# Graph network kernel on one core: two-tensor forms in the message and self stages, accumulating transfers and a ScalarE product in the node stage

**Profile.** One profiled execution on the slowest core, in us unless ns is written; L12 is line 12 of the kernel. 1 busy time (PEld: TensorE's weight loads), 2 busy tenths in 40 slices (PEclk: granted clock), 3 DMA queues, 4 the chain that ended last, 5 costly groups with the idle time before them and its releaser, 6 DMA issues. The chain is left out here.

```text
span 7683.2 us, 113838 instructions
## 1 busy us (share of the span) xinstructions
PE 3085.7 (40%) x14164; PEld 2224.7 (29%) x14164; DVE 4866.2 (63%) x14883; ACT 1224.5 (16%) x3141; POOL 5373.5 (70%) x5181
## 2 busy tenths in 40 slices
PE   6653301111111111111111112138777775788776
PEld 1110001111111111111111111127666664666666
DVE  8966645545445455444554555668888886777798
ACT  0000000000000000000000001224444443444444
POOL 7777777777777777777777777767888887776000
PEclk7655555555555555555555555556666666777787
DMA  4433233333333343343333344544444443554554
GB/s 129 142 98 68 60 64 81 87 76 81 78 85 81 78 85 83 75 85 78 81 85 77 81 91 95 102 97 77 77 78 78 78 77 59 133 135 117 145 142 118
DMA packets 1240097, 697.98 MB, mean 91 GB/s; under 512 B 836746, under 2 KB 1101930, under 8 KB 1239268
## 3 DMA queue, kind: packets, MB, share of 16 engines
q0 software_dynamic: 215680, 193.40, 17.9%
q1 hardware_dynamic: 576559, 340.12, 15.3%
q10 hardware_dynamic: 447478, 161.13, 8.9%
HBM read 409.09 MB, written 304.10 MB: 93 GB/s over the span
## 5 line engine op out<-in xcount | busy, mean ns | idle before, releaser
L689 POOL DMA_INDIRECT got<-run_sums,idx x3528 | 3376.7, 957 | 1096.9 <-issue 1078.6
L1252 DVE TENSOR_TENSOR got<-got,weight 128x256 f32<-128x256 f32 x882 | 376.2, 427 | 1471.8 <-DMA got<-run_sums,idx 1470.4
L1168 DVE SCALAR_TENSOR_TENSOR sums<-sums,same,got 128x64 f32<-128x64 f32 x3528 | 1008.5, 286 | 397.6 <-DVE got L1254 39.4
L1681 PE MATMUL ps<-first_row_t 128*128 128x64 f32 x784 | 270.2, 448 | 1670.4 <-DVE first_row_t L1147 1662.3
L876 ACT ACTIVATE late<-sums,end 128x64 f32<-128x64 f32 x392 | 104.2, 336 | 4924.0 <-DVE sums L1168 4924.0
L1681 PE MATMUL ps<-late,first_row_t 128*128 128x64 f32 x784 | 270.0, 448 | 1299.6 <-DVE first_row_t L1147 1295.9
L758 POOL DMA_INDIRECT aggr_src<-xw,m_add x392 | 652.5, 1665 | 141.4 <-issue 88.5
L1681 PEld LDWEIGHTS ps<-first_row_t 128*128 128x128 f32 x784 | 196.5, 311 | 1744.1 <-DVE first_row_t L1147 1735.8
L1749 PE MATMUL ps<-lo_iota,hi_iota 128*128 128x392 f16 x1568 | 596.0, 389 | 0.0
L1681 PEld LDWEIGHTS ps<-late,first_row_t 128*128 128x128 f32 x784 | 196.4, 311 | 1373.2 <-DVE first_row_t L1147 1369.3
L1765 PEld LDWEIGHTS ps<-mean_h,xw 128*128 128x128 f32 x3136 | 552.4, 239 | 2.1 <-issue 2.0
(11 more groups left out here) (250 smaller groups left out, 7535.3 us busy)
## 6 DMA issues: line engine op xcount, KB each, us to landing
run_sums<-sums SPq DMA_DIRECT2D x882, 128.0 KB, 2.3
got<-run_sums,idx POOLq DMA_INDIRECT x3528
step_dst<-dst_vals ACTq DMA_DIRECT2D x392, 64.0 KB
late<-dst_vals ACTq DMA_DIRECT2D x392, 64.0 KB
dst_x<-step_sum ACTq DMA_DIRECT2D x784, 32.0 KB
aggr_src<-zeros ACTq DMA_DIRECT2D x28, 896.0 KB
totals<-xw SPq DMA_DIRECT2D x196, 128.0 KB, 2.2
src_x<-got SPq DMA_DIRECT2D x14, 896.0 KB, 3.8
```

The lines of the kernel that those rows point to most:

```text
L689: pool.indirect_dma_start(got[b][:, t, :], None, table, OFF(ap=idx[b][:, t:t + 1], axis=0)).then_inc(gathered[b][t // CH], 16)
L1168: V.scalar_tensor_tensor(sums[b][:, t, :], prev, same[:, ds(g * U + t, 1)], rows_s[:, t - c * CH, :], ALU.mult, ALU.add).then_inc(scanned, 1)
L1252: V.tensor_tensor(rows_c, rows_c, bc(step_weight[:, at], D), ALU.mult).then_inc(scaled, 1)
L1681: M(ps_step[h % 2], step_hot[h % 2], step_x[h], start=True, stop=True).then_inc(step_mm, 1)
```

**Old kernel.**

| | us |
|---|---|
| median of 3 runs | 7696.87 |
| lowest, highest | 7691.26, 7699.68 |
| profiled execution, its own time | 7685.0 |
| its span in the profile | 7683.2 |
| VectorE busy | 4866.2 (63%) |
| GpSimd busy | 5373.5 (70%) |
| ScalarE busy | 1224.5 (16%) |
| TensorE matmul busy | 3085.7 (40%) |

**Task.**

```python
def layernorm(x, g, b):                       # eps 1e-6 inside the MLPs, 1e-5 for the rows
    m = mean(x); v = mean(square(x - m))
    return (x - m) * rsqrt(v + eps) * g + b

def mlp(x, layers):                           # two layers: in -> 128 -> 64
    for W, b, g, beta in layers:
        x = layernorm(relu(x @ W + b), g, beta)
    return x

# propagation, ten steps: h = 0.9 * segment_sum(h[src] * weight, dst) + 0.1 * x
x = row_layernorm(x + propagate(x))           # 50000 rows of 64, float32
messages = mlp(concat(x[s], edge_attr))       # 50000 edges, both directions: message stage
aggr = segment_sum(messages, r)
h = mlp(x)                                    # self stage
y = mlp((1 + eps) * h + aggr)                 # node stage
out = row_layernorm(x + y)
```

**Patch.** In the message and self stages, the row mean is multiplied by 1/64 as a 128x8 operation of its own, and the centring is a subtraction of two tensors; before, one operation with a scalar and two tensors did both. The factor 1.1 on the residual input goes out of the stages: the last step of the propagation leaves its sums divided by 1.1, and the epsilon of the row deviation is divided by 1.21. In the node stage, the inputs (both halves of the aggregate and the self output) are summed by accumulating transfers with one VectorE addition left, the last bias is added to the residual rows by an accumulating transfer from a repeated row, and the last product with one over the deviation becomes eight ScalarE copies with a scale per partition.

```diff
+LAST_SHARE = (1.0 - ALPHA) / (1.0 + ALPHA)
...
+            def add_inputs(r, b):
+                if live(r, NROUNDS):
+                    pool.wait_ge(self_loaded[b], 16 * ((NROUNDS + 1 - b) // 2) + 8 * (r - b + 2))
+                    passed()
+                    pool.dma_start(e_agg[b], agg_g[1][:, nodes(r), :], accum_op=ALU.add).then_inc(e_added[b], 16)
+                    pool.wait_ge(e_added[b], 16 * (r - b + 1))
+                    passed()
+                    pool.dma_start(e_agg[b], self_g[:, nodes(r), :], accum_op=ALU.add).then_inc(e_added[b], 16)
+                y = r - 3
+                if live(y, NROUNDS):
+                    pool.wait_ge(e_x1_loaded[1 - b], 8 * (y - (1 - b) + 2))
+                    passed()
+                    pool.dma_start(e_x1[1 - b], rows(beta1["node"][:, :], NS * Q), accum_op=ALU.add).then_inc(e_gathered[1 - b], 16)
...
             def row_centre(at, rows_y, outs):
                 dve.wait_ge(ln_step, LN * (at - 1) + 2)
-                V.scalar_tensor_tensor(outs, bc(y_mn, D), -1.0 / D, rows_y, ALU.mult, ALU.add).then_inc(ln_step, 1)
+                V.tensor_tensor(y_mn, y_mn, mean_d[:, 0:1].to_broadcast([P, NS * Q]), ALU.mult).then_inc(ln_step, 1)
+                dve.wait_ge(ln_step, LN * (at - 1) + 3)
+                V.tensor_tensor(outs, rows_y, bc(y_mn, D), ALU.subtract).then_inc(ln_step, 1)
...
                     V.tensor_reduce(mn, u[b], AX.X, ALU.add).then_inc(mean_sum, NS)
+                    if net is not NODE:
+                        dve.wait_ge(mean_sum, 2 * n - NS)
+                        V.tensor_tensor(mn, mn, mean_d[:, 0:1].to_broadcast([P, NS * Q]), ALU.mult).then_inc(mean_sum, NS)
...
+                    else:
+                        dve.wait_ge(mean_sum, 2 * n)
+                        V.tensor_tensor(u[b], u[b], bc(mn, D), ALU.subtract).then_inc(centred, NS)
...
-                    V.scalar_tensor_tensor(x_in[b][:, 0:Q, :], m_xs[b], 1.0 + ALPHA, x_in[b][:, 0:Q, :], ALU.mult, ALU.add)
+                    V.tensor_tensor(x_in[b][:, 0:Q, :], m_xs[b], x_in[b][:, 0:Q, :], ALU.add)
                     dve.wait_ge(tot_step, Q * (r + 1))
-                    V.scalar_tensor_tensor(x_in[b][:, Q:2 * Q, :], x_in[b][:, Q:2 * Q, :], 1.0 + ALPHA, m_tot[b],
-                                           ALU.mult, ALU.add).then_inc(ln_step, 1)
+                    V.tensor_tensor(x_in[b][:, Q:2 * Q, :], x_in[b][:, Q:2 * Q, :], m_tot[b], ALU.add).then_inc(ln_step, 1)
...
-                    V.scalar_tensor_tensor(e_x[b], e_agg[b], 1.0 + ALPHA, e_got[b][:, :, 0:D], ALU.mult, ALU.add).then_inc(ln_step, 1)
+                    V.tensor_tensor(e_x[b], e_agg[b], e_got[b][:, :, 0:D], ALU.add).then_inc(ln_step, 1)
...
-                    V.tensor_tensor(e_sum[b], e_sum[b], e_agg[b], ALU.add).then_inc(e_step, 1)
...
-                    V.tensor_tensor(e_x[b], e_sum[b], e_self[b], ALU.add).then_inc(e_step, 1)
+                    V.tensor_tensor(e_x[b], e_sum[b], e_agg[b], ALU.add).then_inc(e_step, 1)
...
             # VectorE, node_round
                 add_c0(NODE, r - 2, b)
-                bias(NODE, r - 3, e_y[o])
                 final_rs(r - 4)
                 residual(r - 3, o)
                 u_sums(NODE, r - 2, b)
                 final_sums(r - 3, o)
                 u_centre(NODE, r - 2, b)
                 final_centre(r - 3, o)
-                final_norm(r - 4, b)
...
             # ScalarE
+            def final_norm(y, b):
+                if live(y, NROUNDS):
+                    act.wait_ge(f_norm, 2 * y + 2)
+                    if later(y, 2):
+                        act.wait_ge(out_freed, y - 1)
+                    for q in range(NS * Q):
+                        ins = nc.scalar.activation(e_out[b][:, q, :], e_y[b][:, q, :], ACT.Copy, scale=f_rs_t[:, q:q + 1])
+                    ins.then_inc(masked, 1)
...
                 u_squares(NODE, r - 2, b)
+                final_norm(r - 4, b)
                 final_squares(r - 3, 1 - b)
```

More of the change, by code:

```diff
@@ L191, in build_program @@
         eps_out = sb("eps_out", [P, 1])
+        eps_row = sb("eps_row", [P, 1])
+        mean_d = sb("mean_d", [P, 1])
         zeros = sb("zeros", [P, D])
@@ L227, in build_program @@
         used[0] = 0
-        e_sum, e_self, e_x1, e_sq, e_out = ([carve(NS * Q, D) for _ in range(2)] for _ in range(5))
+        e_sum, e_x1, e_sq, e_out = ([carve(NS * Q, D) for _ in range(2)] for _ in range(4))
         used[0] = max(used[0], for_messages)
@@ L310, in build_program @@
         LAST = 1
-        LN = 6
+        LN = 7
         def rounds(eng, total, lead, tail, body, start=0):
@@ L522, in msg_round @@
                     if later(r, 2):
-                        sp.wait_ge(ln_step, LN * (r - 2) + 3)
+                        sp.wait_ge(ln_step, LN * (r - 2) + 4)
                     sp.dma_start(m_run[b], run_g[LAST][:, at[0], :]).then_inc(m_rows[b], 16)
@@ L587, in node_round @@
                     if later(r, 2):
-                        sp.wait_ge(e_step, 2 * (r - 1))
+                        sp.wait_ge(e_step, r - 1)
                     sp.dma_start(e_agg[b], agg_g[0][:, nodes(r), :]).then_inc(self_loaded[b], 16)
-                    for t, a in ((e_sum, nsum_g), (e_self, self_g)):
-                        sp.dma_start(t[b], a[:, nodes(r), :]).then_inc(e_loaded[b], 16)
+                    sp.dma_start(e_sum[b], nsum_g[:, nodes(r), :]).then_inc(e_loaded[b], 16)
                 y = r - 3
@@ L598, in node_round @@
                 if live(y, NROUNDS):
-                    sp.wait_ge(f_norm, 3 * (y + 1))
+                    sp.wait_ge(masked, CHUNKS * GROUPS + y + 1)
                     for p0, p1 in ((0, 112), (112, FULL)):
@@ L743, in msg_round @@
                     if later(r, 2):
-                        pool.wait_ge(ln_step, LN * (r - 2) + 3)
+                        pool.wait_ge(ln_step, LN * (r - 2) + 4)
                     passed()
@@ L781, in _ @@
             rounds(pool, NROUNDS, LEAD_N, 0, self_gathers)
[L783 to L788, removed]
+            def add_inputs(r, b):
[11 more added lines that the diff above has]
+                    pool.dma_start(e_x1[1 - b], rows(beta1["node"][:, :], NS * Q), accum_op=ALU.add).then_inc(e_gathered[1 - b], 16)
+            rounds(pool, NROUNDS, LEAD_N, 3, add_inputs)
         @program.scalar
@@ L878, in row_squares @@
             def row_squares(at, rows_y):
[L879 to L884, removed]
                 act.wait_ge(ln_step, LN * (at - 1) + 4)
@@ L887, in row_dev @@
                     act.wait_ge(ln_step, LN * (at - 2) + 5)
-                nc.scalar.activation(y_sd, y_v, ACT.Sqrt, bias=eps_out[:, 0:1], scale=1.0 / D).then_inc(ln_act, 1)
+                nc.scalar.activation(y_sq, rows_y, ACT.Square).then_inc(ln_act, 1)
+            def row_dev(at):
+                act.wait_ge(ln_step, LN * (at - 1) + 5)
+                if later(at, 2):
+                    act.wait_ge(ln_step, LN * (at - 2) + 6)
+                nc.scalar.activation(y_sd, y_v, ACT.Sqrt, bias=eps_row[:, 0:1], scale=1.0 / D).then_inc(ln_act, 1)
             def transposed_rows(net, x):
@@ L987, in final_squares @@
                     if later(y, 2):
-                        act.wait_ge(f_norm, 3 * (y - 2) + 1)
+                        act.wait_ge(f_norm, 2 * (y - 2) + 1)
                     nc.scalar.activation(e_sq[b], e_y[b], ACT.Square).then_inc(f_sq, 1)
@@ L992, in final_dev @@
                 if live(y, NROUNDS):
-                    act.wait_ge(f_norm, 3 * y + 1)
+                    act.wait_ge(f_norm, 2 * y + 1)
                     if later(y, 1):
-                        act.wait_ge(f_norm, 3 * (y - 1) + 2)
+                        act.wait_ge(f_norm, 2 * (y - 1) + 2)
                     nc.scalar.activation(f_sd_t, f_v2, ACT.Sqrt, bias=eps_out[:, 0:1], scale=1.0 / D).then_inc(f_sd, 1)
+            def final_norm(y, b):
[6 more added lines that the diff above has]
+                    ins.then_inc(masked, 1)
             def node_round(r, b):
@@ L1060, in graph @@
                 link(V.tensor_tensor(same_next[:, :], dst_f[:, 0:T], dst_f[:, 1:T + 1], ALU.is_equal))
-                link(V.tensor_scalar(end9[:, :], same_next[:, :], -(1.0 - ALPHA), 1.0 - ALPHA, ALU.mult, ALU.add))
+                link(V.tensor_scalar(end9[:, :], same_next[:, :], -LAST_SHARE, LAST_SHARE, ALU.mult, ALU.add))
                 link(V.tensor_tensor(scratch[:, :], dst_f[:, 0:T], dst_f[:, T - 1:T].to_broadcast([P, T]), ALU.is_equal))
@@ L1187, in carries @@
                     dve.wait_ge(carry_added, 16 * s)
-                share = 1.0 - ALPHA if isinstance(s, int) and s == K_STEPS - 1 else 1.0
+                share = LAST_SHARE if isinstance(s, int) and s == K_STEPS - 1 else 1.0
                 V.tensor_scalar(carry[:, :], ps[0][:, 0:D], share, None, ALU.mult).then_inc(carry_ready, 1)
@@ L1323, in row_scale @@
             def row_scale(at, rows_y):
-                dve.wait_ge(ln_step, LN * (at - 1) + 5)
```

(37 more changed lines are left out.)

**After the run.** New time over old: 1.0137, so slower.

| | before | after |
|---|---|---|
| median, us | 7698.27 (4 runs) | 7803.25 (4 runs) |
| lowest, highest | 7691.26, 7700.06 | 7792.85, 7810.46 |
| ratio, 95% interval | | 1.0137, 1.0119 to 1.0155 |
| profiled execution: its time, its span | 7685.0, 7683.2 | 7792.85, 7791.2 |

A forecast was written before the change was run, and what follows sets the result against it. The prediction took VectorE and ScalarE to bound each other in the message, self and node stages. Its sum was 7697 + 66 (small products) + 39 (node stage) - 5 (GpSimd issues) = about 7797 us, range 7730 to 7860.

The forecast's parts named there:

- Two-tensor forms take nothing off VectorE: Message and self stages: a 128x512 scalar_tensor_tensor and a tensor_tensor both run about 0.69 us, so nothing is saved.
- The small products cost 0.45 us a round: Message and self stages: two 128x8 products ahead of the centring delay it 0.45 us a round, +66 us over 147 rounds.
- The bias off VectorE saves nothing: Node stage: removing the bias operation from VectorE gains nothing, since L1573 waits for ScalarE until 7307.18 either way.
- The copies hold ScalarE ahead of the mean squares: Node stage: eight scaled copies, 2.1 us, run on ScalarE before the mean squares on which VectorE's L1332 waits.
- the 4.4: Node stage: forecast stretch from centring L1365 to L1332, 0.85 + 0.54 + 2.1 + 0.54 + 0.4 = 4.4 us, 1.3 us longer.
- The give-back: Node stage: earlier inputs return perhaps 0.4 us a round of the 1.3 us by which the stretch grows.
- about 0.8: Node stage: net growth of about 0.8 us a round, +39 us over 49 rounds.
- The accumulating transfers stay hidden in the rounds: Node stage: accumulating transfers, issued rounds ahead, should stay hidden despite small bias packets on a DMA share near 0.54.
- About 5 us back where the stages meet: Where stages meet: GpSimd issues, shorter without three-operand forms, may return about 5 us.

**Why the prediction was right, and where its terms were off.**

**The main cause.** The changed kernel took 1.0137 times as long (7803.25 against 7698.27 us; 7797 was forecast). The cause has two parts, each shown by runs. First, in the message and self stages two 128x8 products a round now stand on VectorE ahead of the centring, on which the rest of the round hangs. The kernel before with the message and self part alone took 82 us more than without; with the two products then left out it took 7687.28 us, against 7685.6 for the kernel before. Second, in the node stage eight copies on ScalarE stand ahead of values that VectorE waits for. With that product alone put back on VectorE and all else changed, the excess over the kernel before was 52 us instead of 105.

**Two-tensor forms take nothing off VectorE.** Right. The durations stayed (419 against 418 ns at 128x256, 687 against 683 at 128x512, and the fused form itself measured 683 in another run), and the forms without the products ran at ratio 1.0 (0.9991 to 1.001).

**The small products cost 0.45 us a round, +66 us in 147 rounds.** The mechanism was right and the size too small: 57.4 / 97 = 0.59 us a message round and 23.3 / 48 = 0.49 us a self round, +81 us. The 0.45 does not follow from the two figures given beside it: twice 0.17 + 0.15 us would be 0.64. The trace has neither. The first product needs the sum just ahead of it and starts 0.78 us after it, where an independent operation starts after 0.60. The second product does not need the first (it belongs to the other sum, which is long done) and follows 0.17 us later on average in a message round, 0.11 in a self round. The centring needs the second product and starts 0.20 us after it. That makes 1.15 and 1.09 us where 0.59 was, a delay of 0.55 and 0.49 us, and all but 0.04 us of what a round grew by. The section "The DRAIN you can't avoid" of the Trainium skill's page "VectorE: DVE Perf Modes" reports eight copies that took as long with a semaphore after each as with one after the last, and says that "the semaphore costs nothing extra here". Here an independent operation starts after 0.60 us and one that waits for the operation just ahead after 0.78, so the measurement decides: in this kernel that wait costs 0.18 us.

**The bias off VectorE saves nothing.** Right. The stretch from the addition ahead of it to the reciprocal behind it was 1.64 us before and 1.63 us after, since the reciprocal waits for ScalarE either way.

**The copies hold ScalarE ahead of the mean squares: 4.4 us instead of 3.13 from the centring to the next round's first small operation, of which earlier inputs give back 0.4.** Right in kind. The term that was off is the 4.4: it was 4.00 us in the round shown and 3.95 in the mean of 47 rounds, where the kernel before had 3.10. The copies held ScalarE 1.90 us from start to start instead of 2.1, and VectorE went on 0.19 us after the last ScalarE operation had started instead of 0.4. The give-back was sized well: the stretch behind it shrank by 0.61 us and the rest of the round grew by 0.17. Before the change VectorE waited there for a chain that began with the next inputs (inputs, TensorE, ScalarE). These inputs now stand 1.20 us behind the centring instead of 2.52, and that wait is gone. So a full round grew by 0.85 - 0.44 = 0.41 us where about 0.8 was forecast (1.3 - 0.4 would have been 0.9). From the first to the last input addition the stage grew by 16.6 us instead of 39.

**Fill and drain were not in the sum.** The end of the node stage took 6.8 us more. That belongs to the copies: behind the last input addition it was 47.3 and 47.4 us in the two kernels with copies on ScalarE, and 39.0 to 40.5 in the four without. The way from the self stage to the node stage took 5.8 us more. About 2.0 of it lie ahead of the first round's last input addition, where VectorE now waits for two accumulating transfers in a row, the second of which starts only when the first has landed. Before, it waited 11.50 us for one:

```profile
7114.60 0.69 DVE L1392 TENSOR_TENSOR xw<-xw,beta_self 128x512 f32<-128x512 f32 x1
7126.78 0.69 DVE L1538 TENSOR_TENSOR xw<-xw 128x512 f32<-128x512 f32 x1 [11.50 <-DMA xw<-aggr_src]
7127.58 0.69 DVE L1544 TENSOR_TENSOR xw<-xw 128x512 f32<-128x512 f32 x1
```

That was the kernel before; the changed one:

```profile
7197.21 0.69 DVE L1422 TENSOR_TENSOR xw<-xw,beta_self 128x512 f32<-128x512 f32 x1
7203.36 0.98 POOL L789 DMA_DIRECT2D xw<-aggr_src  x1 [58.60 <-DMA xw<-aggr_src]
7208.03 0.89 POOL L792 DMA_DIRECT2D xw<-self_out  x1 [3.69 <-DMA xw<-aggr_src]
...
7212.21 0.69 DVE L1573 TENSOR_TENSOR xw<-xw 128x512 f32<-128x512 f32 x1 [14.31 <-DMA xw<-self_out]
```

From the last operation of the self stage to the last input addition of the first node round that is 12.98 us before and 15.00 after. The other 3.8 us lie at the end of the self stage, and no run separates their cause: with the message and self part alone the whole way grew by 1.4 us, with the node part alone by 1.6.

**The accumulating transfers stay hidden in the rounds.** Right. With the copies back on VectorE and these transfers kept, a node round took 10.00 us where the kernel before had 10.73: alone they are worth about 30 us (7737.17 against 7767.4 us). The change as a whole is thus +82 for the products, -30 for the transfers, +53 for the copies.

**About 5 us back where the stages meet, as GpSimd's issues get shorter without three-operand forms.** Missed, in size and in mechanism: message to self changed by -1.1 us, and the 5 us were worked out from no row. A gather of the self stage took 1140 ns before and 1053 after, but not by the forms: from 6700 to 7000 us it took 1108 ns with the node part alone, which keeps the fused forms, and 1116 ns with the two-tensor forms without products. It was at 1053 to 1058 ns only in the kernels with the products. Nor did it help VectorE, which waited for these gathers five times, 54.4 us in all before and 54.0 after.

**How near the total came.** The total is 6 us off, and that is in part luck, because the terms missed in opposite directions: the products by +15 us, the node stage with its fill and drain by -10, and the 5 us from GpSimd by +4.

**What to carry to other kernels.**

An operation's cost is where it stands, not how long it runs: two operations of 0.17 us ahead of the value that two engines hand to each other cost 0.5 to 0.6 us in each of 147 rounds. Of three operations of 0.69 us in the node stage, two taken off VectorE gave back 0.73 us a round together, and the third, moved to ScalarE, cost 1.08. Work moved to an engine that is busy half of the time still needs a place in that engine's order. Look for a place behind what the other engine waits for, or leave it; no run here tried the copies in such a place. Before a fused operation is split, find out whether the split form runs any shorter; here it did not.

**What the runs showed of the hardware that was not expected.**

Granted clock in the message stage. From 5400 to 6200 us it was 0.68 in the kernel before, 0.69 with the node part alone, 0.64 with the two-tensor forms without products, 0.60 with the products, and 0.58 in the changed kernel. The whole range lies between the levels of 1.2 GHz (0.5) and 2.4 GHz (1.0). TensorE's busy time in those 800 us rose as the clock fell: 633.10 us for 3280 matmuls at 0.69, 674.49 for 3262 at 0.64 and 714.78 for 3148 at 0.60. At 0.64 the round was 13.38 us as in the kernel before at 0.68. These are single profiles, and the 0.64 is not typical of its kernel: over the whole execution the profiled one had the lowest mean clock of ten (0.578; the others 0.584 to 0.597, as the kernel before). With the products every execution lay at 0.570 to 0.585. Why the clock is lower with them no run here tests.

The transfer that adds the bias row. It moves 256 KB like the others but from a row repeated in on-chip memory, in small packets. Transfers in 200 us of the node stage after (KB each, median us from issue to landing):

```profile
xw<-self_out POOLq DMA_DIRECT2D x18, 256.0 KB, 4.2
xw<-beta_node POOLq DMA_DIRECT2D x18, 256.0 KB, 7.4
```

It took 7.4 us to land against 4.2, and packets under 512 bytes went from 2013 to 19659 in those 200 us. The DMA share went from 0.54 to 0.87 with it and the second accumulating transfer, and plain loads of 256 KB landed later (2.7 to 4.1 us, 2.9 to 4.8). No VectorE operation in the rounds waited for any of them.

GpSimd beside VectorE. A gather of the self stage that starts within 0.07 us of the first of two centrings in a row took 2.05 us, where the median gather takes 0.94. This was so with the fused forms and with the two-tensor forms; with the products ahead of the centrings the longest gather took 1.45 us. The Trainium skill's page "GPSIMD Engine Reference", section "1. Specifications", says that GpSimd's on-chip memory interfaces are shared with VectorE, with contention from VectorE instructions with two such inputs. Both forms have two, and the trace agrees in that both come with the same longest gather (2047 ns).
